# Second attention, filter and mixing as one written-out stage

**Profile.** The page is one execution under the profiler, slowest core; times in us unless marked ns, Lnnn a source line. Parts: engine busy times, 40 slices in busy tenths (PEclk is TensorE's granted clock), DMA queues, the critical chain, the costliest instruction groups (busy, mean ns, idle before and its releaser), DMA issues. The chain is left out here.

```text
span 1606.7 us, 28105 instructions
## 1 busy us (share of the span) xinstructions
PE 1188.2 (74%) x8831; PEld 775.2 (48%) x8831; DVE 1112.5 (69%) x5293; ACT 817.6 (51%) x1675; POOL 447.9 (28%) x625
## 2 busy tenths in 40 slices
PE   1878999999996476647486777777777747499974
PEld 0445656565655322212184545545545437366652
DVE  2477665665668566997954999999999960266635
ACT  1444555555553136866552555555554523377751
POOL 0122232232222100000004334344444320157761
PEclk9989999999998698879897566666676757699997
DMA  7000000000000710000000000000000214011110
GB/s 197 20 11 15 14 25 13 20 18 13 25 13 2 86 19 0 0 0 0 0 0 11 8 14 18 14 16 15 16 16 11 50 45 83 23 39 46 41 34 10
DMA packets 69977, 40.09 MB, mean 25 GB/s; under 512 B 38666, under 2 KB 62676, under 8 KB 69844
## 3 DMA queue, kind: packets, MB, share of 16 engines
q1 hardware_dynamic: 68276, 35.32, 9.9%
q10 hardware_dynamic: 1568, 3.18, 0.6%
HBM read 26.73 MB, written 11.76 MB: 24 GB/s over the span
## 5 line engine op out<-in xcount | busy, mean ns | idle before, releaser
L857 DVE TENSOR_TENSOR at_sd<-at_s,at_mk 128x512 f32<-128x512 f32 x64 | 44.2, 690 | 158.5 <-PE at_s L701 158.2
L1696 DVE MATCH_REPLACE8 at_rest<-at_m,at_rest 128x64 f32<-128x64 f32 x768 | 151.0, 217 | 0.0
L806 POOL TENSOR_TENSOR at_pr<-at_sd,at_sm 128x512 f32<-128x512 f32 x64 | 67.1, 1048 | 183.5 <-DVE at_sm L868 183.5
L1408 PE MATMUL at_ring<-at_ht,g_m 128*96 128x512 f32 x128 | 108.4, 999 | 10.9 <-ACT at_ht L1480 10.9
L1694 DVE MAX8 at_m<-at_rest 128x8 f32<-128x64 f32 x768 | 106.8, 217 | 0.9
L1457 PE MATMUL at_f<-g_film,at_ut 97*128 97x256 f32 x128 | 64.4, 657 | 46.9 <-ACT at_ut L1519 46.9
L1422 PEld LDWEIGHTS at_s<-at_ctxt,at_qm 98*128 98x128 f32 x512 | 78.4, 236 | 34.2 <-issue 27.5
L1588 POOL TENSOR_TENSOR at_df<-at_so,at_rest 128x512 f32<-128x512 f32 x32 | 40.5, 1267 | 184.4 <-ACT at_rest L1501 184.4
L701 PEld LDWEIGHTS at_s<-at_kt,at_qt 64*64 64x64 f32 x2048 | 65.5, 136 | 47.1 <-ACT at_vq L683 12.9
L774 ACT COPY at_pts<-at_pt 128x512 f32<-128x512 f32 x64 | 37.5, 587 | 99.2 <-PE at_pt L709 99.2
L1422 PE MATMUL at_s<-at_ctxt,at_qm 98*128 98x64 f32 x512 | 77.9, 318 | 13.1 <-ACT at_ctxt L1482 11.5
(11 more groups left out here) (309 smaller groups left out, 3176.2 us busy)
## 6 DMA issues: line engine op xcount, KB each, us to landing
at_ctxn<-in_ctx SPq DMA_DIRECT2D x32, 192.0 KB, 2.6
at_mk<-mask_rows SPq DMA_DIRECT2D x16, 256.0 KB, 3.5
skewed_taps<-g_taps_sb SPq DMA_DIRECT2D x1, 4096.0 KB, 33.4
mix_tb<-skewed_taps SPq DMA_DIRECT2D x16, 256.0 KB, 4.8
out<-g_x SPq DMA_DIRECT2D x16, 256.0 KB, 2.5
u_t<-at_ut ACTq DMA_DIRECT2D x16, 194.0 KB
mx_ut<-u_t SPq DMA_DIRECT2D x16, 194.0 KB
g_x<-in_x SPq DMA_DIRECT2D x2, 512.0 KB, 5.8
```

What stands on the lines that cost most here:

```text
L806: pool.tensor_tensor(pr[:, t % 2, :, :], sd[:, n % DEEP, :, :], sm[:, n % DEEP, :].unsqueeze(2).to_broadcast([P, 8, SEQ]), ALU.mult).then_ ...
L1408: last = pe.matmul(slot[0:C, :], g.m1[:, k - 1, :], ht[:, x.u, :], start=True, stop=True)
L1696: last = dve.match_replace(rest[:, x.par, k, :], m8[:, x.par, k, r, :], src[:, x.par, k, :], -3.0e38)
```

**Timings so far.**

| what | value |
|---|---|
| median of 3 runs | 1612.42 us |
| the profiled execution, its own time | 1608.52 us |
| its span in the profile | 1606.7 us |
| TensorE busy in the span | 1188.2 us (74%) |
| VectorE busy | 1112.5 us (69%) |
| ScalarE busy | 817.6 us (51%) |
| GpSimd busy | 447.9 us (28%) |

**Computes.**

```python
Q, K, V = x_text @ Wq, x_vision @ Wk, x_vision @ Wv            # 4 heads of 32
scores = einsum('bthd,bghd->bhtg', Q, K) / sqrt(32)
topv, topi = top_k(scores, 32)                                 # 32 of 64 keys
attn = zeros_like(scores).at[bi, hi, ti, topi].set(softmax(topv))
c_t = einsum('btg,bgd->btd', attn.mean(axis=1), V)
x = layernorm(x_text) ; scale_in, shift_in = split(c_t @ W_film_in + b_film_in)
x = x * (1 + gate * scale_in) + gate * shift_in
y = s4d(x, ...)                      # per channel a causal filter over the 64 tokens
scale_out, shift_out = split(c_t @ W_film_out + b_film_out)
xt = x_text + y * (1 + gate * scale_out) + gate * shift_out
xt = xt + gelu(layernorm(xt) @ W1 + b1) @ W2 + b2
return layernorm(xt)
```

**Patch.** The three stages become one, `second_attention`, written out step by step over x from -3 to 44, a half of the attention to a step. On all engines the work on a quad's filter and mixing sits between the attention's pieces. The matrices of all 128 channels are loaded at once and kept; they are used once for every pair of quads (`CHUNK = 2`), so that a product has 8 columns and not 64. The modulated x is kept for four quads, the context stays on chip, and the store and load of `u_t` are gone. The four rounds on VectorE no longer have a memset of one column behind each wait. The normalised x, which VectorE made by TENSOR_SCALAR and ScalarE once more in `mix`, is made once, by ScalarE. The eight small exponentials of the rest become one activation over 512 columns that turns the removed entries into 1 and all others into 0, and GpSimd multiplies in place of subtracting. The addition of the output bias moves from VectorE to GpSimd.

```diff
+HALVES = 2 * QUADS
+CHUNK = 2
+FRONT = (("h", 0), ("q", 0), ("q", 1)), (("q", 2), ("q", 3), ("c", 0))
+FIRST_STEP, LAST_STEP = -3, HALVES + 13
+FILM_OUT, FILTERED, TURNED, BACK, SECOND, LAST = 7, 8, 9, 10, 11, 12
+def quad_at(x, start):
+    q = (x - start) // 2
+    return q if (x - start) % 2 == 0 and quad_there(q) else None
+def filter_piece(x):
+    c, i = divmod(x - (2 * CHUNK + 2), 2 * CHUNK)
+    return (c, i) if i < 2 and 0 <= c < QUADS // CHUNK else None
...
# TensorE: the filter
-                pe.wait_ge(v.t_in[u], 32 * (j + 1))
-                wait(pe, moved, i - 1)
-                for k in range(GR):
-                    for b in range(2):
-                        r = slice(b * SEQ, b * SEQ + SEQ)
-                        last = pe.matmul(bank[u][r, k * TILES:k * TILES + TILES], v.tb[r, u, k, :],
-                                         v.xc[r, :, bass.ds(i * GR + k, 1)].rearrange("p t a -> p (t a)"),
-                                         start=True, stop=True)
+            def filter_tokens(c, i):
+                pe.wait_ge(d_used, dnum("in", 2 * CHUNK * (c + 1) - 1) + 1)
+                to = slot("filter", c, i)
+                n, per = CHUNK * QT, QN // (CHUNK * QT)
+                for k in range(per):
+                    for b in range(2):
+                        r = slice(b * SEQ, b * SEQ + SEQ)
+                        last = pe.matmul(to[r, k * n:k * n + n], v.tb[r, i * per + k, :], xc[r, tiles, i * per + k],
+                                         start=True, stop=True)
# TensorE: the order of a step
+            def body(x):
+                odd, piece = x % 2, filter_piece(x)
+                film_in(x - 2)
+                q = quad_at(x, FILM_OUT)
+                if q is not None:
+                    film_out(q)
+                if not odd and piece:
+                    filter_tokens(*piece)
+                q = quad_at(x, BACK)
+                if q is not None:
+                    back(q)
+                turning = quad_at(x, TURNED)
+                if turning is not None:
+                    turn(turning)
+                front(x + 2)
+                scores(x + 1)
+                mean(x - 1)
+                if turning is not None:
+                    hidden(turning)
+                attend(x - 1)
+                if odd and piece:
+                    filter_tokens(*piece)
+            steps_of(body)
# ScalarE: the order of a step
+                selection(x - 1)
+                q = quad_at(x, -2)
+                if q is not None:
+                    normed_x(q)
+                if not odd and piece:
+                    filtered(*piece)
...
+                front(x + 2)
+                exps(x)
+                take(x + 1)
+                keep_mean(x - 1)
+                if turning is not None:
+                    gelus(turning)
+                keep_attended(x - 1)
+                if odd and piece:
+                    filtered(*piece)
+                q = quad_at(x, FILTERED)
+                if q is not None:
+                    norm(q)
# VectorE: what stands between the eight top steps of a half
+            def between(x, i):
+                out, back, ahead = quad_at(x, FILTERED), quad_at(x, SECOND), quad_at(x, -3)
+                if i == 0:
+                    if out is not None:
+                        out_scale(out)
+                    if back is not None:
+                        second(back)
...
+                if i == 2:
+                    if back is not None:
+                        last_means(back)
+                    total_of(x - 1)
+                if i == 3:
+                    inverse(x - 1)
+                    if out is not None:
+                        first(out)
...
+                if i == 5:
...
+                    in_scale(x - 2)
+                if i == 6:
+                    in_shift(x - 2)
```

More of the change, by code:

```diff
@@ L1252, in _ @@
             over_pairs(dve, body)
[L1255 to L1281, removed]
 class Mixer:
@@ L1289, in __init__ @@
         m = Memory(nc, stack, "mix")
[L1290 to L1294, removed]
+        self.tb = m.sb("tb", (P, D, SEQ))
+        self.t_in = m.sem("t_in")
         self.wgu = m.sb("wgu", (P, EXPERTS, 2 * D))
@@ L1300, in __init__, with add, __call__, half_there @@
         self.experts_in = m.sem("experts_in")
-    def load_blocks(self, sp, g, i, u):
-        for b in range(2):
-            sp.dma_start(self.tb[b * SEQ:b * SEQ + SEQ, u, :, :],
-                         g.toeplitz[:, bass.ds(i * self.CHANNELS, self.CHANNELS), :]).then_inc(self.t_in[u], 16)
-def attention1(nc, a, g):
+class Order:
+    def __init__(self):
+        self.at = {}
+    def add(self, *use):
+        self.at[use] = len(self.at)
+    def __call__(self, *use):
+        return self.at[use]
+HALVES = 2 * QUADS
+CHUNK = 2
+FRONT = (("h", 0), ("q", 0), ("q", 1)), (("q", 2), ("q", 3), ("c", 0))
+FIRST_STEP, LAST_STEP = -3, HALVES + 13
+def half_there(x):
+    return 0 <= x < HALVES
+def quad_there(q):
+    return 0 <= q < QUADS
+def quad_at(x, start):
[5 more added lines that the diff above has]
+    return (c, i) if i < 2 and 0 <= c < QUADS // CHUNK else None
+def evicted_by_scalar():
+    order = Order()
+    for x in range(FIRST_STEP, LAST_STEP):
+        odd, piece = x % 2, filter_piece(x)
+        if not odd and piece:
+            order.add("filter", *piece)
+        q = quad_at(x, TURNED)
+        if q is not None:
+            order.add("turned", q)
+        if half_there(x + 2):
+            for k in FRONT[odd]:
+                order.add(*k, (x + 2) // 2)
+        if q is not None:
+            for c in range(4):
+                order.add("hidden", q, c)
+        if odd and piece:
+            order.add("filter", *piece)
+    return order
+def read_by_vector():
+    order = Order()
+    for x in range(FIRST_STEP, LAST_STEP):
+        if half_there(x - 2):
+            order.add("in", x - 2)
+        q = quad_at(x, FILM_OUT)
+        if q is not None:
+            for i in range(2):
+                order.add("out", q, i)
+        q = quad_at(x, BACK)
+        if q is not None:
+            order.add("back", q)
+    return order
+def second_attention(nc, a, g):
     v = g.v
@@ L1345, in attention1 @@
         minus_scale = m.sb("minus_scale", (P, GROUPS))
+        far = m.sb("far", (P, 1))
         sm = m.sb("sm", (P, 2, GROUPS))
[L1347 removed]
         amb = m.sb("amb", (P, 2, 2, P))
[L1349 removed]
+        ut = m.sb("ut", (C + 1, UT, QN))
         xt = m.sb("xt", (P, 2, 2, D))
[L1351 to L1355, removed]
+        xc = m.sb("xc", (P, XC * QT, D))
@@ new lines, in second_attention @@
+        xq = m.sb("xq", (P, 2, QT, D))
+        nq = m.sb("nq", (P, 2, QT, D))
+        nt = m.sb("nt", (P, QN))
+        hid = m.sb("hid", (P, 4, QN))
+        total = m.sb("total", (P, 2, QT, D))
+        stats1, stats2 = (m.sb(n, (P, 2, QT, 6)) for n in ("stats1", "stats2"))
+        mv1, mv2 = (m.sb(n, (P, 2, QT, 2)) for n in ("mv1", "mv2"))
+        nbf, nbl = (m.sb(n, (P, 2, QT, 1)) for n in ("nbf", "nbl"))
+        ring = [m.ps(f"ring{i}") for i in range(RB)]
+        dring = [m.ps(f"d{i}") for i in range(DB)]
@@ L1363, in _, with steps_of, xc_tiles @@
+        def steps_of(body):
+            for x in range(FIRST_STEP, LAST_STEP):
+                body(x)
+        def xc_tiles(q):
+            return slice(QT * (q % XC), QT * (q % XC) + QT)
         @block.sync
         def _(sp):
[L1365 to L1383, removed]
@@ new lines, in load_experts @@
+            def load_experts():
+                with nc.allow_non_contiguous_dma(reason="small biases, turned"):
+                    for dst, src in (
+                        (v.wgu[:, :, :], a["L1_ffn_gate_up_proj"].rearrange("e h n -> h e n")),
+                        (v.wd[:, :, :], a["L1_ffn_down_proj"].rearrange("e h n -> h e n")),
+                        (v.bgu[:, :, :], a["L1_ffn_gate_up_proj_bias"].rearrange("e (i k) -> i e k", k=2)),
+                        (v.bd[:, :], a["L1_ffn_down_proj_bias"]),
+                    ):
+                        sp.dma_start(dst, src).then_inc(v.experts_in, 16)
@@ new lines, in store @@
+            def store(q):
+                sp.wait_ge(x_ready, q + 1)
+                sp.dma_start(out[q], g.xq(q).rearrange("p (t d) -> p t d", d=D)).then_inc(out_done, 16)
+            def body(x):
+                if x % 2 == 0:
+                    load(x // 2 + 3)
+                if x == 0:
+                    load_blocks()
+                if x == 6:
+                    load_experts()
+                q = quad_at(x, LAST)
+                if q is not None:
+                    store(q)
@@ L1387, in _, with slot, dslot @@
+            load(0)
+            load(1)
+            steps_of(body)
+            sp.wait_ge(out_done, 16 * QUADS)
         @block.tensor
         def _(pe):
+            def slot(*use):
+                n = rnum(*use)
+                wait(pe, r_used, n - RB + 1)
+                return ring[n % RB]
```

(292 more changed lines are left out.)

657 lines of the change are left out of this document (185 added, 472 removed).

**Predicted.** VectorE was to bound the merged stage at 15 us a half step, TensorE second; with filter pieces 17 us a step, 544 us, plus 65 us of tail made 609 instead of 693, so 1527 us, range 1465 to 1585.

**After the run.** The edit cost 1.9% of the run time.

The changed kernel takes 1642.52 us, the median of 4 runs (1637.09 to 1647.13), against 1612.14 us before. The ratio is 1.0189, with a 95% interval of 1.0162 to 1.0216: it is slower, by some 30 us. The profiled execution took 1637.09 us and shows a span of 1635.0 us.

What follows compares the result with a forecast made beforehand.

Steps and rivals of the forecast that it cites:

- what the merge gives VectorE: Merged stage, VectorE: a 13.4 us half step loses about 1.2 us, gains about 2.7; 15 us, 480 us in all.
- the price of the filter: Filter on TensorE: 8-column products need eight times the weight loads; 4,096 records cost about 160 us at full clock.
- TensorE's sum at full clock: Merged stage, TensorE: attention nearer 210 us, mixing 148, filter about 160; near 520 us, the second limit after VectorE.
- how a piece hides: Merged half steps: each filter piece, about 10 us, takes two steps in four to 19 us or so; 17 us a step.
- 92 us follow, not 65: The 13 steps behind the last attention step: filter and mixing have nothing to hide under, 65 us.
- a clock that stays low: TensorE, merged stage: attention 335, mixing 166, filter 225 us; 726 plus 50 of tail, about 1695 us; slower given 0.09.

**Why the prediction was wrong.**

The prediction was 1527 us, 1465 to 1585, with a chance of 0.88 for faster. Measured were 1642.5 us, slower.

**The main cause is the filter on TensorE.** Filtering two quads at a time makes each product 8 columns wide where it was 64, so each of the 128 matrices is loaded eight times as often. The filter went from 512 records (a matmul in the trace, with its weight load) and 29.3 us to 4,096 records and 178.4 us, in a stage in which TensorE was then busy 36.69 of 40 us. With only an eighth of the matrices loaded, each serving eight channels, and everything else left as changed, the kernel took 1478.2 us: 164 us less than the change and 133 less than before. With half of them it took 1537.8 us. Moving the first piece of each pair of quads behind the scores (1646.1 us), or cutting every piece in two (1647.5 us), changed the time by 0.3% or less. No run parts a weight load from the product that it serves.

**Right: what the merge gives VectorE.** The prediction said that a half step (the attention's work on two tiles) of 13.4 us would lose 1.2 and gain 2.7 us on VectorE, 15 us in all, 480 us for the 32. Two figures slipped a little: 434/32 is 13.6, and the rows of the work taken away (31.1 us for 31 halves) give 1.0. VectorE is busy 469 us in the merged stage (881 to 1598 us), and the half steps into which no filter piece falls take 11 to 14.3 us. With the loads cut to an eighth, 31 steps from the first MAX8 of a half, at 875.9 us, to the last, at 1346.9 us, take 15.2 us each, waits included. With no more weight loads than before, the merged stage is faster than three stages in a row (1478.2 us against 1610.9).

**Near in size, in part by luck: the price of the filter.** It was put at about 160 us, from 512 records of 64 columns in 28 to 29 us at clocks of 0.6 to 0.76, brought to full clock; it measured 178.4. These records do not scale with the clock, as two stretches of the filter before show (busy us and instructions of TensorE and of its weight loads first, the clock third from the end):

```profile
1340.00:1344.00 4.00, 4.00 (x76) 4.00 (x76) 0.00 (x0) 1.30 (x1) 0.00 (x0) 0.50 0.35 48
...
1352.00:1356.00 4.00, 3.64 (x66) 3.40 (x62) 0.00 (x0) 2.21 (x2) 0.00 (x0) 1.00 0.70 124
```

That is 53 ns a record at clock 0.50 and 55 at 1.00. Those of 8 columns do scale: 53 ns at 0.50 and 29 at 1.00, from the start of one to the start of the next. At full clock, as the prediction had it, 4,096 of them make 119 us, an estimate; it is the low clock, at which more than half of them ran, that brought the filter to 178.4. Eight times the records came to six times the time. "TensorE: Matmul & The Clock Gate" in the Trainium skill, in its section "LDWEIGHTS (loading the stationary operand)", gives a weight load a time by the columns of the matrix and not by its rows; 64 columns make 53 ns there, an estimate. The trace agrees where the clock is low, 53 ns for a load and its product of 8 columns at a granted clock of 0.50, and is below it at 1.00, 29 ns.

**Wrong: TensorE's sum at full clock.** This is the step that failed. The prediction took the attention's products as "nearer 210 at full clock", the mixing's as 148 us and, with the filter's 160, the sum as near 520 us. In the merged stage TensorE is busy 633.5 of the 717 us from 881 to 1598 us. By groups of products it is 276.5 us for the attention, 214.7 for the mixing and 178.4 for the filter, 669.6 us in all, since the ends of neighbouring groups overlap and count twice there. Full clock is what the mixing had before, with a TensorE busy 36.9 of 40 us; in the merged stage a TensorE just as busy was granted 0.74 to 0.79 (stretches of 40 us from 1040 to 1520 us). The filter's own pieces are where it falls: to 0.50 within a piece that has no gap. The mixing's products, the same in number and shape, took 166.1 us before by the same groups; the second of them took 90.5 us in the merged stage, 69.4 with an eighth of the loads, and 60.0 before.

**Wrong with it: how a piece hides.** 17 us a step were taken, on the thought that steps with a filter piece reach 19 us and the others VectorE's 15. Measured from the first MAX8 of one half to that of the next, the thirteen steps with a piece took 23 to 30 us and the others 11 to 14.3. A piece, 10 to 14 us of nothing else on TensorE, came whole on top of its step: VectorE stood idle 12.53 us around the one at 1418 us. Where in the step a piece stands made no difference, as the run with the first ones moved shows (1646.1 us); TensorE's sum did. The mean is 19.5 us (31 steps from 881.0 to 1484.7 us), so 32 steps are 623 us and not 544, and 92 us follow, not 65, where three of the sixteen pieces still run after the last half's first MAX8: 715 us where 609 were forecast and 691 stood before.

The rival that the prediction named, a clock that stays low, pointed the right way and took too much. It had 726 us on TensorE with the attention still at 335 us; by the same adding up of groups 670 were measured, with the attention at 276.5, where the clock was higher (0.75 in the mean from 881 to 1497 us) than the 0.63 that the prediction had read before. In the filter and the products after it the low clock has a share, which no run here set apart: against the 119 us at full clock, about 59 us of the filter's 178.4 would hang on the clock, an estimate.

**What to carry to other kernels.**

When a stage is cut into smaller pieces so that it can be merged with another, count how often each stationary matrix is loaded: it is the number of pieces, and for products of a few columns the price followed that number, not the columns (8 and 16 columns cost the same 29 or 53 ns a record here). Merging moves work onto whichever engine was thought to have room; add up that engine's work from rows at the clock it may be granted, not at the best one, before trusting the overlap. And when one wait of an engine can be removed and another takes its place, look for the engine that both lead back to.

**What the hardware showed that was not expected.**

TensorE's granted clock fell from 1.00 to 0.50 in the midst of work without a gap. In the filter piece from 1161.8 us on, 142 records start in the first 4.2 us, at clock 1.00, and 112 in the next 6.0 us, at 0.51, with TensorE busy all the time. Fifteen of the sixteen pieces begin at 1.00 and end at 0.50; the first runs at 0.50 throughout. Eight times the columns cost a record about twice the time at full clock, 55 ns (the filter before, 66 records in 3.64 us) against 29 ns, and nothing more where the lower clock holds, 53 ns (76 records in 4.00 us before) against 53. And with an eighth of the loads TensorE rested more and still had the higher clock, 0.83 against 0.75 over the attention's steps.
